# Outer attention: other pairs of heads, one wait per pair, one denominator broadcast per pair

**Profiler page.** One profiled execution on the slowest core, in us unless ns is written; L12 is line 12 of the kernel. 1 busy time (PEld: TensorE's weight loads), 2 busy tenths in 40 slices (PEclk: granted clock), 3 DMA queues, 4 the chain that ended last, 5 costly groups with the idle time before them and its releaser, 6 DMA issues. The chain is left out here.

```text
span 10416.8 us, 82297 instructions; the slowest of 8 cores (10321.2 to 10416.8 us)
## 1 busy us (share of the span) xinstructions
PE 7317.5 (70%) x21944; PEld 2271.7 (22%) x22208; DVE 2452.9 (24%) x4720; ACT 2717.8 (26%) x5163; POOL 409.8 (4%) x544
## 2 busy tenths in 40 slices
PE   1188888989999957777748567667767746866722
PEld 0032211111111112222213223222222212322311
DVE  1102111010101033332321221223333322122144
ACT  1113444544454522222211111112322211111101
POOL 0000000000000000000001101100000010110000
PEclk9985555555555566666659889976566578988955
DMA  9930010000000031211135544531121154553422
GB/s 80 88 77 27 13 25 25 1 25 1 25 1 21 1 78 29 57 29 41 45 72 70 73 82 76 64 76 45 29 57 29 33 91 83 69 75 83 78 97 81
DMA packets 702155, 532.77 MB, mean 51 GB/s; under 512 B 426620, under 2 KB 559836, under 8 KB 701728
## 3 DMA queue, kind: packets, MB, share of 16 engines
q1 hardware_dynamic: 307216, 386.00, 15.8%
q0 software_dynamic: 394512, 141.50, 13.0%
HBM read 466.56 MB, written 176.19 MB: 62 GB/s over the span
## 5 line engine op out<-in xcount | busy, mean ns | idle before, releaser
L1300 PE MATMUL p_pb<-p_hn,p_w 128*128 128x512 bf16 x5524 | 1279.4, 383 | 434.5 <-DMA p_w<-w 255.4
L583 ACT ACTIVATE p_pt<-p_pss 128x512 bf16<-128x512 f32 (+3 forms) x2304 | 1189.8, 560 | 1132.3 <-PE p_pss L360 841.1
L381 PE MATMUL p_psz<-p_pt,p_v 128*65 128x512 bf16 x2304 | 1212.8, 630 | 69.7 <-DVE p_zt L485 69.7
L360 PE MATMUL p_pss<-p_qtb,p_kt 64*128 64x512 bf16 (+3 forms) x2304 | 1139.1, 569 | 157.1 <-ACT p_pt L583 147.5
L1300 PEld LDWEIGHTS p_pb<-p_hn,p_w 128*128 128x128 bf16 (+1 forms) x5632 | 533.4, 98 | 1180.4 <-issue 605.9
L1315 PE MATMUL p_pb<-p_h,p_w 128*128 128x512 bf16 (+1 forms) x2756 | 650.4, 388 | 56.1 <-DVE p_x L1239 43.5
L785 PE MATMUL p_pb<-p_xq,p_wqkv 128*128 128x512 bf16 x1007 | 289.3, 454 | 492.9 <-DMA p_xq<-xb 390.6
L1050 ACT ACTIVATE p_pt<-p_pb 128x128 bf16<-128x128 f32 (+1 forms) x960 | 409.4, 437 | 847.6 <-PE p_pb L847 846.0
L1229 DVE SCALAR_TENSOR_TENSOR p_h<-p_pb,p_bc,p_glu 128x512 bf16<-128x512 f32 x352 | 264.5, 751 | 1287.1 <-PE p_pb L1300 1287.1
L1261 ACT ACTIVATE p_glu<-p_pb,p_bc 128x512 bf16<-128x512 f32 x352 | 242.0, 687 | 1233.2 <-PE p_pb L1300 1232.9
L859 PE MATMUL p_pb<-p_pt,p_vr 128*65 128x512 bf16 x960 | 494.4, 632 | 97.2 <-DVE p_pt L975 97.2
(11 more groups left out here) (147 smaller groups left out, 5960.1 us busy)
## 6 DMA issues: line engine op xcount, KB each, us to landing
p_w<-w POOLq DMA_DIRECT2D x336, 256.0 KB, 4.2
xf<-p_x SPq DMA_DIRECT2D x256, 256.0 KB, 3.8
p_xf<-xf SPq DMA_DIRECT2D x16, 2048.0 KB, 13.0
p_hf<-xf SPq DMA_DIRECT2D x32, 1024.0 KB, 8.0
p_xr<-xf SPq DMA_DIRECT2D x16, 2048.0 KB, 8.9
p_in<-resid POOLq DMA_DIRECT2D x32, 512.0 KB, 13.8
xf<-p_stage SPq DMA_DIRECT2D x32, 512.0 KB, 19.7
p_x0f<-xf SPq DMA_DIRECT2D x8, 2048.0 KB, 9.4
```

The costliest lines, as they stand in the source:

```text
L360: inst = t.matmul(ps_s[GS % 3][:, off:512], kt_bf[(g % 2) * 64:(g % 2) * 64 + 64, (g // 2) * T + kt * 128:(g // 2) * T + kt * 128 + 128], ...
L381: t.matmul(ps_z[h % 2][0:65, 0:512], v_bf[:, kt * 520 + g * 65:kt * 520 + g * 65 + 65], pt[GS % 8][:, 0:512], start=(kt == 0), stop=(kt == ...
L583: s.activation(pt[GS % 8][:, off:512], ps_s[GS % 3][:, off:512], AF.Exp, scale=0.125).then_inc(sE.sem, 1)
L1300: inst = t.matmul(pb[bank + gi % 2][0:jw, :] if jw < 128 else pb[bank + gi % 2][:, :], w1buf[:, (seq % 2) * NC * 128 + kc * jw: (seq % 2) ...
```

**Old kernel.**

| what | value |
|---|---|
| time, three runs | median 10520.89 us (10418.37 to 10621.52) |
| profiled execution | 10418.37 us; span of its slowest core 10416.8 us |
| busy over the span | TensorE 7317.5 us (70%), ScalarE 2717.8 us (26%), VectorE 2452.9 us (24%) |
| value matmuls L381 | 2304, 1212.8 us busy, from 839.8 to 3707.3 us of the span |
| score matmuls L360 | 2304, 1139.1 us busy |
| exponentials L583 | 2304, 1189.8 us busy |
| stretch 2150 to 2600 us | TensorE busy 413.66 us, ScalarE 226.08 us, VectorE 52.79 us, granted clock 0.51 |
| the same stretch, ln and exp of a denominator | 588 and 626 ns each, 16 of each |

**Task.**

```python
def _L0_attn_ref(resid, W_Q, W_K, W_V, W_out, b_out):   # resid (8, 4096, 1024), 16 heads of 64
    q = jnp.einsum('bsd,dhe->bshe', resid, W_Q)
    q = q.reshape(batch, seq, N_GROUPS, GROUP_SIZE, D_HEAD)   # 8 groups of 2 heads
    k = jnp.einsum('bsd,dge->bsge', resid, W_K)
    v = jnp.einsum('bsd,dge->bsge', resid, W_V)
    scores = jnp.einsum('bqgre,bkge->bgrqk', q, k) / jnp.sqrt(jnp.float32(D_HEAD))
    causal_mask = jnp.triu(jnp.ones((seq, seq), bool), k=1)
    scores = jnp.where(causal_mask, jnp.float32(-1000000.0), scores)
    probs = jax.nn.softmax(scores, axis=-1)
    z = jnp.einsum('bgrqk,bkge->bqgre', probs, v)
    z = z.reshape(batch, seq, N_HEADS, D_HEAD)
    out = jnp.einsum('bshe,ehd->bsd', z, W_out) + b_out
    return out
...
x = _layernorm(x + _L0_attn_ref(x, ...))
x = _layernorm(x + _L0_ffn_ref(x, ...))   # two layers of local attention and feed-forward
```

**Change tried.** The heads are taken in the pairs (0,2), (1,3), (4,6) and so on, in place of (0,1), (2,3). In TensorE's program the waits of the two heads are merged into one ahead of the two score matmuls, and one ahead of the two value matmuls; ScalarE waits once for both score tiles. The denominators of both heads go into rows 0 and 64 of one tile, and one fp32 matmul with a selector matrix [65, 128] broadcasts both; one copy of 128 partitions and one counter step replace two of 64.

```diff
@@ -255,23 +260,24 @@
     def gidx(qb, h, kt):
         return cumS[qb] + h * nkts[qb] + kt
 
+    PAIRS = [(0, 2), (1, 3), (4, 6), (5, 7), (8, 10), (9, 11), (12, 14), (13, 15)]
     SIDX, PIDX, MSIDX, ORD_S = {}, {}, {}, {}
     for qb in range(NQB):
         nkt = nkts[qb]
         order_S, order_PV = [], []
-        for hp in range(8):
-            h0, h1 = 2 * hp, 2 * hp + 1
+        for hA, hB in PAIRS:
             for kt in range(nkt):
-                order_S += [(h0, kt), (h1, kt)]
+                order_S += [(hA, kt), (hB, kt)]
                 if kt >= 1:
-                    order_PV += [(h0, kt - 1), (h1, kt - 1)]
-            order_PV += [(h0, nkt - 1), (h1, nkt - 1)]
+                    order_PV += [(hA, kt - 1), (hB, kt - 1)]
+            order_PV += [(hA, nkt - 1), (hB, nkt - 1)]
         sidx = {u: cumS[qb] + i + 1 for i, u in enumerate(order_S)}
         pidx = {u: cumS[qb] + i + 1 for i, u in enumerate(order_PV)}
         em_order = []
-        for h_ in range(16):
-            for kt_ in range(4 * qb + 1, nkt):
-                em_order.append((h_, kt_))
+        for hA, hB in PAIRS:
+            for h_ in (hA, hB):
+                for kt_ in range(4 * qb + 1, nkt):
+                    em_order.append((h_, kt_))
         mpos = {u: i + 48 * qb + 1 for i, u in enumerate(em_order)}
         msidx = {}
         for u in order_S:
@@ -353,8 +362,6 @@
                     qch = (h // 4) * 2 + h % 2
                     qhf = (h // 2) % 2
                     GS = sidx[(h, kt)] - 1
-                    if GS >= 3:
-                        t.wait_ge(sE.sem, b_sE + GS - 2)
                     off = max(0, (kt - 4 * qb) * 128)
                     diag = kt >= 4 * qb
                     inst = t.matmul(ps_s[GS % 3][:, off:512],
@@ -372,42 +379,45 @@
                 def emit_PV(h, kt):
                     g = h // 2
                     GS = sidx[(h, kt)] - 1
-                    t.wait_ge(sE.sem, b_sE + sidx[(h, kt)])
-                    if kt == 0 and 16 * qb + h - 1 > 0:
-                        t.wait_ge(vZ.sem, b_vZ + 16 * qb + h - 1)
-                    nmz = msidx[(h, kt)]
-                    if nmz > 0:
-                        t.wait_ge(vM.sem, b_vM + nmz)
-                    t.matmul(ps_z[h % 2][0:65, 0:512],
+                    t.matmul(ps_z[ZBANK[h]][0:65, 0:512],
                              v_bf[:, kt * 520 + g * 65:kt * 520 + g * 65 + 65],
                              pt[GS % 8][:, 0:512],
                              start=(kt == 0), stop=(kt == nkt - 1)).then_inc(tP.sem, 1)
                     tP.val += 1
 
-                def emit_bcast(hh):
-                    t.wait_ge(vR.sem, b_vR + 16 * qb + hh + 1)
-                    if 16 * qb + hh >= 1:
-                        t.wait_ge(vBC.sem, b_vBC + 16 * qb + hh)
-                    t.matmul(ps_bc[0][0:64, 0:512], ones64f[64:65, 0:64],
-                             dn_s[64:65, 0:512], start=True, stop=True).then_inc(tB.sem, 1)
+                def emit_pair_bcast(p):
+                    t.wait_ge(vR.sem, b_vR + 8 * qb + p + 1)
+                    if 8 * qb + p >= 1:
+                        t.wait_ge(vBC.sem, b_vBC + 8 * qb + p)
+                    t.matmul(ps_bc[0][0:128, 0:512], sel65_f[0:65, 0:128],
+                             dn_s[0:65, 0:512], start=True, stop=True).then_inc(tB.sem, 1)
                     tB.val += 1
 
-                for hp in range(8):
-                    h0, h1 = 2 * hp, 2 * hp + 1
+                for p, (hA, hB) in enumerate(PAIRS):
                     for kt in range(nkt):
-                        emit_S(h0, kt)
-                        emit_S(h1, kt)
-                        if hp >= 1 and kt == 0:
-                            emit_bcast(2 * hp - 2)
-                        if hp >= 1 and kt == 1:
-                            emit_bcast(2 * hp - 1)
+                        GSb = sidx[(hB, kt)] - 1
+                        if GSb >= 3:
+                            t.wait_ge(sE.sem, b_sE + GSb - 2)
+                        emit_S(hA, kt)
+                        emit_S(hB, kt)
+                        if p >= 1 and kt == 0:
+                            emit_pair_bcast(p - 1)
                         if kt >= 1:
-                            emit_PV(h0, kt - 1)
-                            emit_PV(h1, kt - 1)
-                    emit_PV(h0, nkt - 1)
-                    emit_PV(h1, nkt - 1)
-                emit_bcast(NH - 2)
-                emit_bcast(NH - 1)
+                            t.wait_ge(sE.sem, b_sE + sidx[(hB, kt - 1)])
+                            nmz = max(msidx[(hA, kt - 1)], msidx[(hB, kt - 1)])
+                            if nmz > 0:
+                                t.wait_ge(vM.sem, b_vM + nmz)
+                            if kt == 1 and 16 * qb + 2 * p > 0:
+                                t.wait_ge(vZ.sem, b_vZ + 16 * qb + 2 * p)
+                            emit_PV(hA, kt - 1)
+                            emit_PV(hB, kt - 1)
+                    t.wait_ge(sE.sem, b_sE + sidx[(hB, nkt - 1)])
+                    nmz = max(msidx[(hA, nkt - 1)], msidx[(hB, nkt - 1)])
+                    if nmz > 0:
+                        t.wait_ge(vM.sem, b_vM + nmz)
+                    emit_PV(hA, nkt - 1)
+                    emit_PV(hB, nkt - 1)
+                emit_pair_bcast(7)
 
             def TA(qb):
                 t.wait_ge(vZ.sem, b_vZ + 16 * (qb + 1))
@@ -470,27 +480,28 @@
                         v.memset(pt[GS % 8][:, 0:off], 0.0).then_inc(vM.sem, 1)
                         vM.val += 1
 
-                msets_h(0)
-                msets_h(1)
-                for hp in range(8):
-                    for h in (2 * hp, 2 * hp + 1):
-                        v.wait_ge(tB.sem, b_tB + 16 * qb + h + 1)
-                        v.wait_ge(vZ.sem, vZ.val)
+                msets_h(PAIRS[0][0])
+                msets_h(PAIRS[0][1])
+                for p, (hA, hB) in enumerate(PAIRS):
+                    v.wait_ge(tB.sem, b_tB + 8 * qb + p + 1)
+                    v.wait_ge(vZ.sem, vZ.val)
+                    v.tensor_copy(bc_s[0:128, 0:512],
+                                  ps_bc[0][0:128, 0:512]).then_inc(vBC.sem, 1)
+                    vBC.val += 1
+                    v.wait_ge(vBC.sem, vBC.val)
+                    for pos, h in enumerate((hA, hB)):
                         qch = (h // 4) * 2 + h % 2
                         qhf = (h // 2) % 2
-                        v.tensor_copy(bc_s[0:64, 0:512],
-                                      ps_bc[0][0:64, 0:512]).then_inc(vBC.sem, 1)
-                        vBC.val += 1
-                        v.wait_ge(vBC.sem, vBC.val)
                         v.tensor_tensor(zt_bf[qhf * 64:qhf * 64 + 64,
                                               (qb % 2) * NC * 512 + qch * 512:
                                               (qb % 2) * NC * 512 + qch * 512 + 512],
-                                        ps_z[h % 2][0:64, 0:512], bc_s[0:64, 0:512],
+                                        ps_z[pos][0:64, 0:512],
+                                        bc_s[pos * 64:pos * 64 + 64, 0:512],
                                         ALU.mult).then_inc(vZ.sem, 1)
                         vZ.val += 1
-                    if 2 * hp + 2 < NH:
-                        msets_h(2 * hp + 2)
-                        msets_h(2 * hp + 3)
+                    if p + 1 < 8:
+                        msets_h(PAIRS[p + 1][0])
+                        msets_h(PAIRS[p + 1][1])
 
             def VA(qb):
                 xs = (qb % 2) * NC * 512
@@ -553,15 +564,20 @@
 
         @blk.scalar
         def _(s):
-            def den_scalar(qb, h):
+            def den_pair(qb, p, hA, hB):
                 pidx = PIDX[qb]
-                if 16 * qb + h >= 1:
-                    s.wait_ge(tB.sem, b_tB + 16 * qb + h)
-                s.wait_ge(tP.sem, b_tP + pidx[(h, nkts[qb] - 1)])
-                s.activation(dn_s[64:65, 0:512], ps_z[h % 2][64:65, 0:512],
+                if 8 * qb + p >= 1:
+                    s.wait_ge(tB.sem, b_tB + 8 * qb + p)
+                s.wait_ge(tP.sem, b_tP + pidx[(hB, nkts[qb] - 1)])
+                s.activation(dn_s[0:1, 0:512], ps_z[0][64:65, 0:512],
+                             AF.Ln).then_inc(sch.sem, 1)
+                sch.val += 1
+                s.activation(dn_s[64:65, 0:512], ps_z[1][64:65, 0:512],
                              AF.Ln).then_inc(sch.sem, 1)
                 sch.val += 1
                 s.wait_ge(sch.sem, sch.val)
+                s.activation(dn_s[0:1, 0:512], dn_s[0:1, 0:512],
+                             AF.Exp, scale=-1.0)
                 s.activation(dn_s[64:65, 0:512], dn_s[64:65, 0:512],
                              AF.Exp, scale=-1.0).then_inc(vR.sem, 1)
                 vR.val += 1
@@ -570,21 +586,20 @@
                 nkt = nkts[qb]
                 sidx, pidx = SIDX[qb], PIDX[qb]
                 order_S = ORD_S[qb]
-                for hp in range(8):
```

(37 more changed lines are left out.)

**Predicted.** The prediction took TensorE, 92% busy at the lower clock, to bound the outer attention. Overlapping score matmuls (367 us) and a shorter change of pair (135 us) take about 500 us off 10520.89: 10010 us, range 9700 to 10330.

**Outcome.** Faster: a run takes 6.8% less time than it did.

The changed kernel is faster. Over 12 executions of each the medians are 9813.51 us against 10409.75 us; the ratio is 0.9325, 95% interval 0.929 to 0.936, about 700 us less. The ratio leaves out executions in which one die ran at a lower clock than the other, the medians do not; that is why they lie a little closer together.

What follows compares the result with a forecast made beforehand.

Steps and rivals of the forecast that it cites:

- the likeliest case: Outer attention: score matmuls side by side save 367 us, a shorter change of pair 135; together about 500 of 10520.89 us.
- a case kept beside it: Outer attention: clock rises as more of the array works, step falls towards 1.25 us, 896 times 0.3 more, about 9750.
- The size of the overlap: Score matmuls of the 896 steps without a mask matmul: side by side, about 0.41 us less a step, 367 us.
- The clock: TensorE in the outer attention: the sum took the lower level, 1.2 GHz, at a granted clock of 0.51.
- The change of pair: First logarithm to the next pair's second value matmul: 7.8 us instead of 9.97, 2.1 less, 64 times, 135 us.
- the worst case: Inner steps: score matmuls stay serial, ScalarE's wait delays 1152 steps by 0.43 us, about 10880; slower by over 2%: 0.03.

**Why the prediction was right, and where it was too small.**

The prediction was 10010 us for a median of 10520.89, a gain of 510 us or 4.8%; the measured gain is 6.75%, about 700 us. The direction and the mechanism were right. The sum of the likeliest case was too small, because it left the clock at its lower level; a case kept beside it, in which the clock rises, stood at 9750 us, a gain of 770.

- **The main cause.** With the new pairs the two 64-row score matmuls stand next to each other on different halves of the partitions and run side by side: two take 0.61 us, where they took 1.03. Undoing the pairing alone, with all the rest of the change kept, brought the kernel back to a ratio of 0.986 to the one before and the attention from 2218 to 2807 us (core 4; 2902 before). The new pairs alone, put into the kernel before, brought its attention to 2060 us. Putting a value matmul between the two score matmuls, with the new pairs kept and each head waiting for itself, gave a ratio of 1.011. The Trainium skill, "TensorE: Matmul & The Clock Gate", section "Part 3: Packing small matmuls — row/col tiling", describes this concurrency of different row groups; the trace agrees with 0.61 us for two.
- **The size of the overlap** was forecast at 0.41 us a step, 367 us in all, and a new step of about 1.55 us. At the lower clock the step is 1.53 us instead of 1.96: 0.43 us. Right.
- **The clock** is the step that failed. The prediction kept 1.2 GHz in its sum and left a rise to a case beside it. In the attention the granted clock went from 0.53 to 0.76 (core 4): in one change of pair that was read on core 0 it falls to 0.50 and is back at 0.81 some four steps later, where the step is 1.29 us; elsewhere it comes back to 1.00, with a step of 1.25. Of the 589 us that hang on the pairing on core 4, 896 times 0.43, or 385 us, are the overlap at the lower clock; the other 204 are what the clock adds. Over all eight cores the clock of the attention was 0.74 to 0.84 in the four kernels in which the score matmuls overlap and 0.53 or 0.54 in the four in which they do not, with TensorE 90% busy in those. That it goes with the overlap is shown; wider value matmuls without overlap did not raise it, and why it rises with the overlap was not settled.
- **The change of pair**, the way from the last value matmuls of two heads over their denominators to the first of the next two, was forecast as 7.8 us instead of 9.97, 135 us in all. The one read in the trace takes 7.8 us, but the term was too large by some 16 to 56 us: with the pairing undone the rest of the change gained 95 us, and giving the logarithm, exponential, broadcast and copy back to each head cost 79 us of attention on core 4 and 119 on core 2. Two things make it smaller. The count began at the first logarithm, which now waits for the sums of both heads and so starts 0.4 us later against the last value matmul: counted from the end of that one, 9.65 us became 7.96, 108 us for 64 changes. And one change of pair stood for all 64, though they differ: another one of the kernel before, with the clock at 0.92, took 9.09 us (3060.12 to 3069.21) where the one read took 9.97.
- **The merged waits** had no term, only a part in the worst case, as a delay of ScalarE. They cost nothing at the lower clock, where the step is 1.53 us with and without them. They do at the higher clock, where ScalarE sets the pace: at a clock of 1.00 a step is 1.25 us with them, ScalarE standing still for 0.16, and 1.04 without them, 40 exponentials following one another without a pause. With each head waiting for itself again the attention took 1996 us instead of 2218 on core 4, both at a mean clock of 0.76, and with the new pairs alone, waits and denominators as before, 2060. So the whole change gained less than the new pairs alone would have: 684 us of attention against 841.

**What to carry to other kernels.**

Where a contraction has 64 rows, put two matmuls whose operands lie on different halves of the partitions directly one after the other, into different PSUM buffers as here, and look in the timeline whether two take as long as one; a full-height matmul between them undoes it. When such a change makes TensorE faster, look at which engine sets the pace afterwards: a merged wait that was free while TensorE was the bound cost about 0.2 us at every step once ScalarE was. Work out the sum at both levels of the clock, as the level may change with the work.

**What was not expected of the hardware.**

- At more than 90% busy (2623.95 of 2901.57 us) the granted clock stayed at 0.53 in the attention of the kernel before; at 76% busy (1693.58 of 2217.59 us) in the changed kernel it was 0.76. In this case the busier TensorE was the one with the lower clock.
- Once the clock was up, it stayed up until the next change of pair with ScalarE as the bound, also where the waits of the second score matmul spread the two apart (at a clock of 1.00 the two took 0.50 and 0.62 us in turn, where the merged wait gave 0.39).
- Score and value matmuls in turn cost 0.24 us a step more than two and two of a kind, both without overlap and at a clock of 0.50 (2.20 against 1.96 us).
